# One block for assignment, slice attention, mixing and the second graph layer's table, with scan units handled in pairs

## The diff under test

The four stages from `assign` to `begin` become one block. They share eight PSUM banks, `slice_a` and the table take their working tiles from the memory of XT (free after the scores), and semaphores (`z_out`, `copied`, `mixed`, `finished`) stand in place of the three barriers. Mixing and projection go by lots of five tiles, in turns on TensorE; the bias is added once for each lot. X is stored after the table and no longer first. In the scan, fills and products cover both halves of the channels in one instruction of 128x1024; the scans stay single.

```diff
-                stage("assign", assign_stage, C, XN, XT, w_log, b_log, SWT, Z)
-                stage("slice_a", slice_attention_stage, C, A, Z, mix)
-                stage("mix", mix_stage, C, A, SWT, mix, X)
+                with together("assign", "slice_a", "begin") as (s, a, g):
+                    banks = [s.ps(f"bank{i}", [P, 512]) for i in range(8)]
+                    z_out, copied, mixed = s.sem("z_out"), s.sem("copied"), a.sem("mixed")
+                    spare = XT[:].rearrange("p k n -> p (k n)")
+                    assign_stage(nc, s, C, XN, XT, w_log, b_log, SWT, Z, banks, z_out, copied)
+                    slice_attention_stage(nc, a, C, A, Z, mix, banks, spare, z_out, copied, mixed)
+                    mixer = Mixer(g, A, SWT, mix, X, banks[6:8], mixed)
+                    later_begin_stage(nc, g, C, D, A, X, XN, C["ed"], banks[0:4], mixer, spare)
...
-            stage("begin", later_begin_stage, C, D, A, X, XN, C["ed"])
...
+class Mixer:
...
+    def lot_pe(self, pe, q):
+        if q == 0:
+            pe.wait_ge(self.mixed, self.NZ)
+        for t in range(q * self.LOT, (q + 1) * self.LOT):
+            if t >= 2:
+                pe.wait_ge(self.added, t - 1)
+            for z in range(self.NZ):
+                ins = pe.matmul(self.y_ps[t % 2], self.SWT[:, z, t * P:(t + 1) * P], self.mix[:, z, :], start=(z == 0), stop=(z == self.NZ - 1))
+            ins.then_inc(self.made, 1)
+    def lot_rows(self, v, q):
...
+        for t in range(q * self.LOT, (q + 1) * self.LOT):
+            v.wait_ge(self.made, t + 1)
+            v.tensor_tensor(self.X[:, t, :], self.X[:, t, :], self.y_ps[t % 2], ALU.add).then_inc(self.added, 1)
+        v.wait_ge(self.added, (q + 1) * self.LOT)
+        v.tensor_tensor(self.X[:, lot, :], self.X[:, lot, :], self.b_row[:].unsqueeze(1).to_broadcast([P, self.LOT, DIM]), ALU.add).then_inc(self.finished, 1)
+        v.wait_ge(self.finished, q + 1)
...
 # later_begin_stage
             table.load_weights(sp)
-            sp.dma_start(D["x"].rearrange("(t p) d -> p t d", p=P), X[:]).then_inc(kept, 16)
+            mixer.load(sp)
             scores.store_clear(sp)
             table.store_table(sp)
+            sp.wait_ge(mixer.finished, TILES // mixer.LOT)
+            sp.dma_start(D["x"].rearrange("(t p) d -> p t d", p=P), X[:]).then_inc(kept, 16)
             sp.dma_start(D["z"].rearrange("(t p) d -> p t d", p=P), XN[:]).then_inc(kept, 16)
...
             table.weights(v)
-            table.norm_all(v)
+            for q in range(table.LOTS):
+                mixer.lot_rows(v, q)
+                table.lot_stats(v, q)
+                if q:
+                    table.lot_rows(v, q - 1)
+            table.lot_rows(v, table.LOTS - 1)
...
-            table.table_pe(pe)
+            ahead = 0
+            for n in range(len(table.pairs)):
+                while ahead < min((2 * n + 1) // table.LOT + 3, table.LOTS):
+                    mixer.lot_pe(pe, ahead)
+                    ahead += 1
+                table.turn(pe, n)
+                if n:
+                    table.project(pe, n - 1)
+            table.project(pe, len(table.pairs) - 1)
...
 # Mamba.vector
+        def fill(n):
...
+            if n >= 2:
+                v.wait_ge(self.scans, (n - 1) * KT)
+            v.tensor_tensor(pair(self.feed, n, W), self.U[:, self.slot(c), :, 0:W], both(n, 0, W), ALU.mult).then_inc(self.feeds, 1)
+        def see(n):
...
+            v.tensor_tensor(pair(self.seen, n, W), pair(self.state, n, W), both(n, 1, W), ALU.mult).then_inc(self.seens, 1)
...
-            if i + 2 < len(self.units):
-                fill(i + 2)
-            if i + 1 < len(self.units):
+            if m == 0:
+                if i // KT + 1 < SPANS * STATES:
+                    fill(i // KT + 1)
                 scan(i + 1)
-            if c and s == 0 and m == 0:
-                finish(c - 1)
-            see(i)
+            else:
+                if i + 1 < len(self.units):
+                    scan(i + 1)
+                if c and s == 0:
+                    finish(c - 1)
+                see(i // KT)
```

More of the change, by code:

```diff
@@ L270, with __init__ @@
     LOTS, LOT, XTS, OUTS = 5, 5, 2, 4
-    def __init__(self, st, C, D, X, XN, W, a_src, a_dst, esd, banks, loaded):
+    def __init__(self, st, C, D, X, XN, W, a_src, a_dst, esd, banks, loaded, spare=None):
         self.C, self.D, self.X, self.XN, self.W, self.a_src, self.a_dst, self.esd, self.loaded = C, D, X, XN, W, a_src, a_dst, esd, loaded
@@ L277, in __init__ @@
         self.rows = XN if XN is not None else st.sb("n_rows", [P, self.slots, DIM])
[L278 to L281, removed]
+        self.w_raw, self.a_row = st.sb("w_raw", [P, KT, DIM]), st.sb("a_row", [P, 2, DIM])
+        wide = DIM + 2 * HEADS
+        if spare is None:
+            spare = st.sb("spare", [P, 2 * KT * P * self.XTS + self.OUTS * HROW + KT * (wide + DIM)])
+        at = 2 * KT * P * self.XTS
+        self.xt = spare[:, 0:at].rearrange("p (x k n) -> p x k n", x=self.XTS, k=KT)
+        self.out_rows = spare[:, at:at + self.OUTS * HROW].rearrange("p (o n) -> p o n", o=self.OUTS)
+        at += self.OUTS * HROW
+        self.w = spare[:, at:at + KT * wide].rearrange("p (k n) -> p k n", k=KT)
+        at += KT * wide
+        self.prod = spare[:, at:at + KT * DIM].rearrange("p (k n) -> p k n", k=KT)
         self.pt = [banks[i][:].rearrange("p (k s n) -> p k s n", k=KT, s=2) for i in (0, 1)]
@@ L917, in _, with later_begin_stage @@
             summed.cross_pe(pe)
-def later_begin_stage(nc, st, C, D, G, X, XN, ed):
-    banks = [st.ps(f"bank{i}", [P, 512]) for i in range(4)]
+def later_begin_stage(nc, st, C, D, G, X, XN, ed, banks, mixer, spare):
     raw, esd = st.sb("raw", [P, STREAM, HEADS]), st.sb("esd", [P, TILES, 2 * HEADS])
     kept, spread_out = st.sem("kept"), C["spread"]
-    table = NormTable(st, C, D, X, XN, G["L1_gnn_gat_w"], G["L1_gnn_gat_a_src"], G["L1_gnn_gat_a_tgt"], esd, banks, None)
+    table = NormTable(st, C, D, X, XN, G["L1_gnn_gat_w"], G["L1_gnn_gat_a_src"], G["L1_gnn_gat_a_tgt"], esd, banks, None, spare)
     spread_to = spread_out.base + 16 * TILES
@@ L987 @@
     SLOTS, DEEP = 4, 4
-    POOL_FEEDS = ()
     SMALL = 1.0 / 64
@@ L1022, in __init__ @@
          self.omade, self.oout) = (sem(n) for n in names)
-        self.feeds = [sem(f"feeds{m}") for m in range(KT)]
+        self.feeds = sem("feeds")
         self.units = [(c, s, m) for c in range(SPANS) for s in range(STATES) for m in range(KT)]
@@ L1042, in load_bc @@
         if n >= self.SLOTS:
-            for m in range(KT):
-                sp.wait_ge(self.feeds[m], n - self.SLOTS + 1)
+            sp.wait_ge(self.feeds, n - self.SLOTS + 1)
         sp.dma_start(self.rows[:, n % self.SLOTS, 0, 0:self.cols(c)], self.D["bc"][s, at].partition_broadcast(P)).then_inc(self.b_in[n % self.SLOTS], 16)
         if n >= self.SLOTS:
-            sp.wait_ge(self.seens, (n - self.SLOTS + 1) * KT)
+            sp.wait_ge(self.seens, n - self.SLOTS + 1)
         sp.dma_start(self.rows[:, n % self.SLOTS, 1, 0:self.cols(c)], self.D["bc"][s + STATES, at].partition_broadcast(P)).then_inc(self.c_in[n % self.SLOTS], 16)
@@ L1189, in pe @@
                 out_tile(4 * (c - 1) + (s - 2) // 3)
-            pe.wait_ge(self.seens, i + 1)
+            pe.wait_ge(self.seens, i // KT + 1)
             pe.matmul(self.y_ps[m][:, 0:W], C["ident"][:], self.seen[:, i % self.DEEP, 0:W], start=False, stop=s == STATES - 1).then_inc(self.sums, 1)
@@ L1293, in gpsimd @@
         for i, (c, s, m) in enumerate(self.units):
[L1294 to L1301, removed]
             yield
@@ L1362, in scan @@
             v.wait_ge(self.decays, i + 1)
-            v.wait_ge(self.feeds[m], i // KT + 1)
+            v.wait_ge(self.feeds, i // KT + 1)
             if i >= self.DEEP:
-                v.wait_ge(self.seens, i - self.DEEP + 1)
+                v.wait_ge(self.seens, (i - self.DEEP) // KT + 1)
                 v.wait_ge(self.ends, min((i - self.DEEP) // KT + 1, last_end))
@@ L1368, in scan @@
             v.tensor_tensor_scan(self.state[:, i % self.DEEP, 0:W], self.decay[m][:, 0:W], self.feed[:, i % self.DEEP, 0:W], start, ALU.mult, ALU.add).then_inc(self.scans, 1)
[L1370 to L1374, removed]
+        pair = lambda a, n, W: a[:, n * KT % self.DEEP:n * KT % self.DEEP + KT, 0:W]
+        both = lambda n, which, W: self.rows[:, n % self.SLOTS, which:which + 1, 0:W].to_broadcast([P, KT, W])
+        def fill(n):
+            c, s, _ = self.units[n * KT]
+            W = self.cols(c)
             if s == 0:
@@ L1377, in fill @@
             v.wait_ge(self.b_in[n % self.SLOTS], 16 * (n // self.SLOTS + 1))
[L1378 to L1390, removed]
+            if n >= 2:
+                v.wait_ge(self.scans, (n - 1) * KT)
+            v.tensor_tensor(pair(self.feed, n, W), self.U[:, self.slot(c), :, 0:W], both(n, 0, W), ALU.mult).then_inc(self.feeds, 1)
+        def see(n):
+            W = self.cols(self.units[n * KT][0])
```

(65 more changed lines are left out.)

## The computation

```python
# layer 2: slice attention over softmax weights
fx_mid = (x @ W_fx + b_fx) ...;  x_mid = (x @ W_x + b_x) ...
slice_weights = softmax((x_mid @ W_slice + b_slice) / temp)        # nodes x 8 heads x 64 slices
slice_norm  = slice_weights.sum(over nodes)
slice_token = einsum('bhnc,bhng->bhgc', fx_mid, slice_weights) / (slice_norm + 1e-5)
q, k, v = slice_token @ W_q, slice_token @ W_k, slice_token @ W_v
out_slice = softmax(q k^T * SCALE) @ v
x = x + (slice_weights applied to out_slice) @ W_out + b_out

# layer 3, on layernorm(x): graph attention and a state-space scan of the rows ordered by degree
proj = xn @ gat_w.T;  s_src, s_tgt = (proj * a_src).sum(-1), (proj * a_tgt).sum(-1)
dA = exp(dt[:, :, None] * A);  dBx = (dt * xc)[:, :, None] * Bm[:, None, :]
def step(h, t): h = dA_t * h + dBx_t;  return (h, h @ C_t)         # 256 channels x 16 states
```

## Baseline

| What | Before |
|---|---|
| median of three runs | 3005.75 us |
| the profiled execution: its time, its span | 3002.5 us, 3000.8 us |
| PE, DVE, ACT, POOL busy over the span | 56%, 65%, 45%, 36% |
| from the last matmul of `assign` to the first work of `later` on VectorE | 901.9 to 1094.2 us |
| DVE busy in 1700 to 2048 us, inside the scan | 340.67 of 348 us |
| TensorE's granted clock in that stretch | 0.61 |
| ACT, POOL busy in that stretch | 231.26 us, 147.77 us |
| scan units on DVE, first fill to last | 1406.4 to 2044.6 us |

### One profiled run, no edit

How to read it: one execution, slowest core, us unless ns; L and a number is a source line. 1 busy time by engine, 2 the same in 40 slices (tenths; PEclk the granted TensorE clock), 3 DMA queues, 4 the chain that set the end, 5 groups by cost and what they waited for, 6 DMA issues and landing times. The chain is left out here.

```text
span 3000.8 us, 25822 instructions
## 1 busy us (share of the span) xinstructions
PE 1670.2 (56%) x5813; PEld 929.1 (31%) x5813; DVE 1943.2 (65%) x4098; ACT 1350.3 (45%) x4256; POOL 1074.4 (36%) x1042
## 2 busy tenths in 40 slices
PE   4200000002896717651666666664027999999998
PEld 4200000001674602220121222223014555556556
DVE  7978687777673517887999999996664331331321
ACT  3079788861220204453666666673134232333333
POOL 1767777733000367766444444443020000000000
PEclk9555555555896858875566656656568999999999
DMA  4256766642000456557676667664152000000000
GB/s 124 64 179 235 234 222 211 221 162 53 1 0 17 147 140 211 195 196 256 190 234 217 220 206 230 190 189 142 64 179 88 1 7 8 1 7 8 1 8 8
DMA packets 175991, 379.99 MB, mean 127 GB/s; under 512 B 36102, under 2 KB 94117, under 8 KB 162406
## 3 DMA queue, kind: packets, MB, share of 16 engines
q1 hardware_dynamic: 129446, 252.51, 24.6%
q0 software_dynamic: 46400, 125.94, 14.7%
HBM read 224.11 MB, written 154.24 MB: 126 GB/s over the span
## 5 line engine op out<-in xcount | busy, mean ns | idle before, releaser
L551 POOL DMA_INDIRECT later_got<-table_d,src_idx x416 | 478.6, 1150 | 402.1 <-ACT later_bank L572 253.4
L1191 PE MATMUL later_bank<-later_arena,ident 128*128 128x512 f32 (+1 forms) x448 | 370.9, 930 | 213.1 <-DVE later_arena L1390 213.0
L551 POOL DMA_INDIRECT first_got<-table_d,src_idx x416 | 403.2, 969 | 185.2 <-issue 120.3
L572 ACT ACTIVATE first_bank<-first_got,first_weight 128x65 f32<-128x65 f32 x1648 | 401.8, 299 | 72.9 <-DVE first_run L649 72.6
L2394 DVE SCALAR_TENSOR_TENSOR X<-tail_y_ps,tail_share,X 128x256 f32<-128x256 f32 x200 | 83.5, 477 | 345.8 <-PE tail_y_ps L2158 345.8
L572 ACT ACTIVATE later_bank<-later_got,later_weight 128x65 f32<-128x65 f32 x1216 | 306.2, 299 | 1.9 <-DVE later_run L649 1.9
L2247 ACT ACTIVATE tail_h<-tail_p,tail_shift,tail_scale 128x512 f32<-128x512 f32 (+1 forms) x224 | 151.6, 727 | 341.2 <-PE tail_p L2139 230.0
L1191 PEld LDWEIGHTS later_bank<-later_arena,ident 128*128 128x128 f32 x448 | 105.9, 287 | 460.0 <-DVE later_arena L1390 448.8
L1262 ACT ACTIVATE later_bank<-later_DT,later_a 128x512 f32<-128x512 f32 (+1 forms) x224 | 144.2, 644 | 225.8 <-DVE later_arena L1368 219.3
L1368 DVE TENSOR_TENSOR_SCAN later_arena<-later_bank,later_end,later_arena 128x512 f32<-128x512 f32 (+1 forms) x192 | 219.0, 1141 | 0.2 <-issue 0.2
L649 DVE SCALAR_TENSOR_TENSOR first_run<-first_run,same_prev,first_bank 128x260 f32<-128x260 f32 x360 | 171.8, 477 | 40.2 <-ACT first_bank L572 37.9
(11 more groups left out here) (439 smaller groups left out, 3261.5 us busy)
## 6 DMA issues: line engine op xcount, KB each, us to landing
sums_d<-first_run SPq DMA_DIRECT2D x52, 1056.0 KB, 4.5
sums_d<-later_run SPq DMA_DIRECT2D x52, 1056.0 KB, 5.2
later_rows<-bc_d SPq DMA_DIRECT2D x192, 256.0 KB, 4.8
first_got<-table_d,src_idx POOLq DMA_INDIRECT x416, 3.0
later_got<-table_d,src_idx POOLq DMA_INDIRECT x416
expert_w<-in_L_ffn_W SPq DMA_DIRECT2D x2, 2048.0 KB, 11.2
table_d<-first_out_rows SPq DMA_DIRECT2D x25, 132.0 KB, 1.7
table_d<-begin_out_rows SPq DMA_DIRECT2D x25, 132.0 KB, 2.0
```

Of the source, the lines that this page charges most:

```text
L551: pool.indirect_dma_start(self.got[:, slot, u, :], None, self.D["table"], bass.IndirectOffsetOnAxis(self.C["src_idx"][:, col:col + 1], 0)) ...
L572: ins = act.activation(self.lanes[n % self.LANES][:, cells], self.got[:, g % self.RING, u, cells], ACT.Copy, scale=self.weight[:, g % 2, h ...
L1191: pe.matmul(self.y_ps[m][:, 0:W], C["ident"][:], self.seen[:, i % self.DEEP, 0:W], start=False, stop=s == STATES - 1).then_inc(self.sums, 1)
```

## A guess before measuring

The order of the stages was taken to bind from assignment to `later`, and VectorE the scan. From 3005.75 us, 22 us for the first and 14 us for the second came off, giving 2970 us, range 2953 to 2986.

## Measured

New time over old: 0.9886, so faster.

The changed kernel takes 2972.14 us (median of four runs, 2971.29 to 2972.21), against 3005.65 us before: a ratio of 0.9886, with a 95% interval of 0.9869 to 0.9903, so 33.5 us less (29 to 39 by the interval). The forecast was 2970 us.

What follows compares the result with a forecast made beforehand.

Steps and rivals of the forecast that it cites:

- Pairing, forecast at 14 us: Scan on VectorE: two operations become one; less the overlap of neighbours, some 0.06 us for each of 224 pairs, 14 us.
- the sum of durations, which promised 33 us: Scan on VectorE: 146 ns for each of 224 pairs by recorded durations, 33 us, set aside because neighbouring instructions overlap.
- No new waits in the scan: Scan: no wait of the new order seems to bind, as decays, sums and buffers keep two units of room.
- slow case: Scan: VectorE waits 0.4 us for sums or decays in each of 112 pairs, 45 us, 3029 us; chance of slower 0.04.
- The stretch before the scan, forecast at 22 us: Assignment to `later`: GpSimd's scatters end 25 us earlier, taken as 22 for stores lying right ahead of the read back.
- The early loading of weights: Slice attention: its weight load runs under the assignment instead of after the barrier, so about 9 us go.
- the end of GpSimd's chain: Before the read back: seven row scatters and 25 of scores follow the last lot, ending near 1057, not 1082: 25 us.
- 3 us aside: End of the stretch before `later`: 22 us taken instead of 25, since stores of X and Z lie ahead of the read back.

## Looking back

### Why the prediction was right

The 33.5 us have two main causes of about the same size. Joining the stages brought the start of `later` forward by 16.1 us (1094.20 to 1078.07 us), and pairing the scan's fills and products shortened the scan by 14.6 us (641.8 to 627.2 us from its first instruction on VectorE to its last). With the single units put back and the block kept, the kernel took 2988.15 us, with the scan at 641.2 us again and the block's gain intact (`later` at 1077.78 us).

**Pairing, forecast at 14 us: right, and for the reason given.** The forecast did not take the sum of durations, which promised 33 us, but the distance between starts. It took some 0.06 us for each of 224 pairs. Averaged over the timelines, a fill of 128x512 took 0.60 us from start to start and one of 128x1024 took 1.14 us; the products took 0.58 and 1.12 us. That is 0.07 and 0.05 us for a pair, and with the narrower units of the last span about 13 of the 14.6 us. VectorE's busy time on these two lines fell by 30 us (275.7 to 245.7), twice what the clock on the wall gained, because the recorded end of an instruction overlaps the start of the next. The Trainium skill ("Perfetto Trace Analysis", section "Optimizing Scalar/DVE Operations") gives a data-access overhead of about 60 ns of engine time per VectorE instruction on SBUF, and says that the profiled latency shows about twice that because the half for the write acknowledgement overlaps with the next instruction; the trace agrees, with about 65 ns saved per pair (14.6 us in 224 pairs) where durations showed 0.12 to 0.14 us.

**No new waits in the scan: right.** The forecast's slow case was that VectorE would wait 0.4 us in each pair for TensorE's sums or ScalarE's decays. VectorE's listed waits in the scan stayed at 4.6 us in all; on the sums it waited 1.3 us (2.2 before), and on the decays no wait is listed.

**The stretch before the scan, forecast at 22 us: the mechanism was right in part, the size was 16.** The early loading of weights was sized well: the slice attention started 9.65 us earlier against about 9 forecast. The step that failed is the end of GpSimd's chain, its 25 scatters of normed rows and 25 of scores. The forecast, by lots of five tiles, had seven scatters of rows left when the last lot's rows came at about 1015 us, so an end near 1057. In fact the rows of the fourth lot came no earlier than those of the fifth, since VectorE normed them, at 1016.42 us, only after adding up the fifth and taking its statistics, and TensorE started to mix the fifth late, at 1003.42 us, behind three pairs of projection. Ten scatters of rows were left at 1017.11 us, and the chain's last fetch came at 1062: 20.5 us earlier than before, and not 25.

**The forecast reached its figure by way of the lots, and they add nothing to the time.** With all 25 tiles mixed first and norm and projection behind them, in one block, the kernel took 2972.64 us, against 2972.14 with the lots. Its scatters began 28 us later but ran without gaps, so its chain ended only 3.2 us later, and there the read back was issued 1.1 us behind the last scatter of scores and not 4.17, as the stores of X and Z had started 5 us earlier and landed by about 1060 us. What gained was that work no longer stood behind barriers. Without lots mixing started 9.65 us earlier than in the kernel before (10.68 with lots), and the norm that follows it 17.2 us earlier (996.49 instead of 1013.73 us), since the table's weights were now loaded ahead and prepared under the mixing; the chain's last fetch came the same 17.2 us earlier. The parts of the block were not put back one by one, so how these us divide among them is read from the timelines alone.

**Two smaller terms.** The read back of the scattered scores was issued 4.17 us after the last scatter and not 1.13 as before, because the stores of X and Z (6.4 MB, issued at 1039 and 1041 us) were in flight until about 1065 us (Z took 24.5 us to land); with the bulk of them taken away it was 1.1 us again. The forecast set 3 us aside for that, and this was right. At the end of the block VectorE stood idle for 3.71 us instead of 2.44 before its next work, and so it did in every kernel with the block; this was not foreseen, and its cause was not tested. The three terms account for the stretch: the chain's end 20.5 us earlier, less 3.0, less 1.3, is 16.2 against 16.1 measured.

**The stores are a second bound beside the chain.** Mixing all lots first ended the chain 5.3 us earlier and gained nothing (2974.32 us): the read back then took 10.6 us to land instead of 4.5. With the bulk of both stores moved to the start of the block, on old data, the same order took 168.7 us from the assignment's last copies to `later` instead of 178.5, and the changed kernel's own order 173.5 instead of 176.5 us. Storing X alone earlier gained nothing (2975.21 us), since the table's stores were pushed back behind it and Z took its place at the end. The Trainium skill ("DMA: Bandwidth & Descriptors", section "Issuing engines are not separate DMA queues") says that transfers issued by SyncE, ScalarE and GpSimd run on the same 16 DMA engines and interleave; the trace agrees, as in the kernel before the 13 scatters of scores that GpSimd issued beside SyncE's store of Z took a median of 5.3 us to land, and the 12 behind it 2.1 us.

The forecast summed 36 us; the traces show 30.6 us between the two spans, nearly all of the difference being the 6 us of the block. The timed 33.5 us lie between them, because the profiled execution of the kernel before (3002.5 us) was 3 us below its own median. So the mechanism of the pairing was forecast well, that of the block only in part, and that the sum came within about 2 us of the measured time is partly luck.

### What to carry to other kernels

Cost a merged instruction by the distance between the starts of its neighbours, not by recorded durations: here the durations promised 33 us and 14.6 came. Where a chain of single scatters follows a stage, what counts is when its last inputs are ready, and not when its first ones are; here a start 28 us earlier, paid for with gaps, ended the chain 3.2 us earlier. Before a chain is made to end earlier, look at what else is in flight at its end: here 6.4 MB of stores that the read back did not need held it up.

### What the runs showed of the hardware that was not expected

TensorE's mean granted clock in the scan rose from 0.60 to 0.71 of full speed, although its work did not change (568 records in both); the clock steps between two levels, 1.2 and 2.4 GHz, and more of the time was at the higher one. With single units its sums came two matmuls at a time, mostly with 0.7 to 1.8 us idle before them (median 0.8); with pairs they come four at a time, with a median of 2.3 us idle before them. Its busy time fell from 422.79 to 352.70 us. With the single units put back it was 0.61 and 417.26 us, so pairing did it; that the larger groups are the reason was not tested by itself. These are the windows of before and after (PE, PE weight loads, VectorE, ScalarE, GpSimd busy us, then the clock, the DMA share and GB/s):

```profile
1406.00:2048.00 642.00, 422.79 (x568) 140.98 (x568) 632.91 (x1180) 420.12 (x1469) 279.71 (x245) 0.60 0.67 209
```

```profile
1389.00:2016.00 627.00, 352.70 (x568) 136.32 (x568) 617.70 (x955) 415.03 (x1469) 286.37 (x244) 0.71 0.69 214
```

It gave nothing to the time here, since VectorE binds the scan and waits for the sums only 2.2 us in all before and 1.3 after.
